# Gathers and scatters on GpSimd issued singly, one behind each pair of its multiplications, in a fused MoE, attention and MoE kernel

## What was changed

On GpSimd, each group's eight gathers for the next one were issued as four behind head 3 and four behind head 6, and its eight scatters as two behind each of heads 12 to 15. Now one gather follows each of the two `normalise` calls of heads 3, 4, 6 and 7, and one scatter each of the two of heads 12 to 15. On VectorE the second addition of the gathered rows moves from head 7 to head 8. Work and transfers are the same in number and size.

```diff
+GATHER_HEADS = (3, 4, 6, 7)
@@ VectorE, attention_group
                         if h == 5:
                             add_half(a + 1, 0)
-                        if h == 7:
+                        if h == 8:
                             add_half(a + 1, 1)
@@ GpSimd
+            def gather_one(g, t, c):
+
+                if t % 2 == 0 and c == 0:
+                    pool.wait_ge(add_step, 4 * (2 * g + t // 2))
+                    pool.sem_inc(pool_passed, 1)
+                at = g * TILES + t
+                p.indirect_dma_start(got_at[2 * (t % 2) + c], None, y_rows[0:MT * P, :],
+                                     bass.IndirectOffsetOnAxis(ap=row_u[:, c, at:at + 1], axis=0)).then_inc(s_got, 16)
+
+            def scatter_one(r, t, t0, c):
+                p.indirect_dma_start(x_slots, bass.IndirectOffsetOnAxis(ap=slot_u[:, c, t0 + t:t0 + t + 1], axis=0),
+                                     xn_at[t], None).then_inc(s_scatter[scatter_part(r)], 16)
+
@@ GpSimd, attention_group
                 for h in range(2, NH):
-                    head(a * NH + h)
-                    if route:
-                        q, r = lr_pair(a - 1), RB + a - 1
-                        if h == 2:
-                            ln_rstd(q, lr_call(a - 1), TILES)
-                        if h == NH - TILES:
-                            routed(r, TILES)
-                        if h >= NH - TILES:
-                            scatter(r, (h - (NH - TILES),), (a - 1) * TILES, xn_at)
+                    H = a * NH + h
+                    for c in range(2):
+                        normalise(H - 1 + c, 1 - c)
+                        if sums and h in GATHER_HEADS:
+                            gather_one(a + 1, GATHER_HEADS.index(h), c)
+                        if route and h >= NH - TILES:
+                            if h == NH - TILES and c == 0:
+                                routed(RB + a - 1, TILES)
+                            scatter_one(RB + a - 1, h - (NH - TILES), (a - 1) * TILES, c)
+                    if route and h == 2:
+                        ln_rstd(lr_pair(a - 1), lr_call(a - 1), TILES)
                     if sums:
                         q = la_pair(a + 1)
-                        if h == 3:
-                            gather_half(a + 1, 0)
-                        if h == 6:
-                            gather_half(a + 1, 1)
                         if h == 10:
                             ln_rstd(q, la_call(a + 1), TILES)
```

## The computation

```python
def _L0_attn_ref(x, W_K, W_Q, W_V, W_O):       # 16 heads of 128
    scores = jnp.einsum('biph,biqh->biqp', k, q)
    masked = scores * mask - 1e10 * (1.0 - mask)
    attn = softmax(masked / sqrt(d_head), axis=-1)
    z = jnp.einsum('biqp,biph->biqh', attn, v)
    return jnp.einsum('df,bqf->bqd', W_O, z_flat)

def _L0_ffn_ref(x, gate_up_proj, down_proj, router_w):   # 8 experts, hidden 176, top 2
    probs = softmax(h @ router_w.T)
    vals, idx = lax.top_k(probs, 2)            # normalised to a sum of 1
    # for each expert: y = silu(gate) * up @ dp.T;  out += combine * y

x = x + 0.5 * ffn(layernorm(x))
x = x + attn(layernorm(x))
x = x + 0.5 * ffn(layernorm(x))
```

## Where the time went without the edit

| | |
|---|---|
| time, median of 3 (lowest to highest) | 1745.28 us (1744.3 to 1745.38) |
| profiled execution, its own time | 1745.1 us |
| its span | 1743.3 us |
| mean granted clock of TensorE | 0.963 |
| busy: TensorE, VectorE, ScalarE, GpSimd | 1556.7, 1047.1, 776.6, 560.5 us |
| GpSimd's multiplications (L1342, 512) | 248.4 us, 505 ns each |
| GpSimd's gathers (L1328, 92) | 91.0 us, 990 ns each |

### Its profile

One profiled execution on the slowest core, in us unless ns is written; L12 is line 12 of the kernel. 1 busy time (PEld: TensorE's weight loads), 2 busy tenths in 40 slices (PEclk: granted clock), 3 DMA queues, 4 the chain that ended last, 5 costly groups with the idle time before them and its releaser, 6 DMA issues.

```text
span 1743.3 us, 32406 instructions
## 1 busy us (share of the span) xinstructions
PE 1556.7 (89%) x10304; PEld 1428.9 (82%) x10304; DVE 1047.1 (60%) x3520; ACT 776.6 (45%) x2213; POOL 560.5 (32%) x828
## 2 busy tenths in 40 slices
PE   5497992999999999999999999999999999559992
PEld 5487991889888888988888888898888999458992
DVE  6777664455556565565655555565565555577785
ACT  1343553444444444444444444444444444325551
POOL 2765002322232333333233333223323223210175
PEclk9998995999999999999999999999999999779996
DMA  6392433000000000000000000000000101133485
GB/s 237 108 302 78 127 110 133 13 13 2 1 25 1 25 13 14 19 13 20 7 19 14 13 19 19 13 7 19 16 10 26 30 30 42 41 112 110 135 250 170
DMA packets 71568, 102.65 MB, mean 59 GB/s; under 512 B 9328, under 2 KB 59120, under 8 KB 71408
## 3 DMA queue, kind: packets, MB, share of 16 engines
q1 hardware_dynamic: 39536, 48.14, 9.0%
q0 software_dynamic: 12288, 33.57, 6.1%
q10 hardware_dynamic: 19584, 18.88, 3.1%
HBM read 58.48 MB, written 42.07 MB: 58 GB/s over the span
## 4 chain that ended last, share of the span: by engine, by line
PE 72%; DVE 14%; POOL 6%; issue 5%; ACT 2%; DMA 1%; DVEq 0%; SPq 0%; POOLq 0%; ACTq 0%
PE bank L428 16%; PE bank L429 15%; PE bank L430 15%; PE bank L564 6%; PE bank L582 5%; PE bank L571 5%; PE bank L563 3%; POOL hi_plain L1328 3%; PE bank L583 3%; POOL area L1342 2%; PE bank L474 1%; PE bank L441 1%; PE bank L504 1%; DVE wall_lo L876 1%; PE bank L451 1%
## 5 line engine op out<-in xcount | busy, mean ns | idle before, releaser
L1342 POOL TENSOR_TENSOR area<-area,rsum 128x128 f32<-128x128 f32 (+1 forms) x512 | 248.4, 505 | 769.7 <-DVE rsum L1162 769.5
L691 ACT ACTIVATE area<-bank 128x512 f32<-128x512 f32 (+1 forms) x528 | 283.1, 538 | 440.6 <-PE bank L430 230.4
L428 PE MATMUL bank<-wall_hi,xhi 128*128 128x256 f32 (+2 forms) x1088 | 357.6, 329 | 20.4 <-DVE xlo L1074 20.0
L783 ACT ACTIVATE area<-area,nmax 128x128 f32<-128x128 f32 (+1 forms) x512 | 228.0, 447 | 257.4 <-DVE nmax L1156 257.4
L1168 DVE COPY area<-bank 128x384 f32<-128x384 f32 x256 | 142.6, 557 | 326.0 <-PE bank L571 325.1
L430 PE MATMUL bank<-wall_hi,xlo 128*128 128x256 f32 (+2 forms) x1088 | 322.4, 296 | 0.0
L429 PE MATMUL bank<-wall_lo,xhi 128*128 128x256 f32 (+2 forms) x1088 | 321.6, 296 | 0.0
L1156 DVE CUSTOM_DVE_ANT_0 area<-bank,causal 128x128 f32<-128x128 f32 (+1 forms) x512 | 162.6, 355 | 136.5 <-PE bank L564 134.5
L428 PEld LDWEIGHTS bank<-wall_hi,xhi 128*128 128x128 f32 (+1 forms) x1088 | 209.5, 193 | 29.1 <-issue 26.9
L428 PE MATMUL bank<-xhi,wall_hi 128*128 128x512 f32 x512 | 213.4, 417 | 8.1 <-DVE xlo L1139 5.3
L429 PEld LDWEIGHTS bank<-wall_lo,xhi 128*128 128x128 f32 (+1 forms) x1088 | 210.1, 193 | 0.1
(11 more groups left out here) (147 smaller groups left out, 2860.4 us busy)
## 6 DMA issues: line engine op xcount, KB each, us to landing
area<-x_slots SPq DMA_DIRECT2D x144, 128.0 KB
y_rows<-area ACTq DMA_DIRECT2D x72, 256.0 KB
lo_plain<-ffn_w_dram SPq DMA_DIRECT2D x16, 608.0 KB, 6.9
resid<-x_dram SPq DMA_DIRECT2D x8, 512.0 KB, 7.4
lo_plain<-qk_w_dram SPq DMA_DIRECT2D x8, 512.0 KB
lo_plain<-vo_w_dram SPq DMA_DIRECT2D x8, 512.0 KB, 7.3
out_dram<-resid SPq DMA_DIRECT2D x8, 512.0 KB, 3.3
x_slots<-causal SPq DMA_DIRECT2D x17, 128.0 KB
```

Source lines behind the costliest of these rows:

```text
L428: mm(out_, a_hi, b_hi, start=start, stop=False, **kw)
L691: copy = lambda o, i: nc.scalar.activation(o, i, ACT.Copy)
L783: nc.scalar.activation(prob[b][:, cs], prob[b][:, cs], ACT.Exp, bias=nmax[:, b, i:i + 1], scale=-1.0, accum_out=psum_e[:, b, i:i + 1]).the ...
L1342: p.tensor_tensor(prob[b][:, cs], prob[b][:, cs], rsum[:, b, i:i + 1].to_broadcast([P, w]), ALU.mult).then_inc(norm_done, 1)
```

## Measured

New time over old: 0.9884, so faster.

The changed kernel took 1724.6 us (median of 4 runs, 1723.87 to 1725.76) beside 1745.33 us for the kernel before (4 runs on the same chip): ratio 0.9884, 95% interval 0.9869 to 0.9899. That is 20.7 us less, where 12.4 us less was forecast (1732.9 us, range 1729 to 1740). The mean granted clock, 0.963 before, is 0.964 after.

A forecast was written before the change was run, and what follows sets the result against it. The prediction took TensorE to bound the attention stage. Removing its waits behind four gathers (7 us) and behind addition with `topk_a` (5.4 us) summed to 12.4 us, so 1732.9 us, range 1729 to 1740.

The forecast's parts named there:

- first kind of stall: TensorE waits on GpSimd's multiplications, 8.6 us, at head 3 behind four gathers; forecast gain 7 us over seven groups.
- that of the second: TensorE waits on VectorE's copy of the turned probabilities, 6.4 us, at head 7; forecast gain 5.4 us over six groups.
- TensorE bounds the stage, so a removed wait comes off the end: Attention stage: TensorE idles only in short waits of about 1,100 us; waits removed shorten the end, other GpSimd work is hidden.
- A row of four gathers holds one multiplication back by about 1.3 us: GpSimd at head 3: gathers about 1.25 us apart make the next multiplication about 1.3 us late; one per gap delays nothing.
- 3.1 to 4.7 us that the prediction gives for an ordinary pair: GpSimd: an ordinary multiplication pair was said to start this long after the last one.
- Price of 1.0 us per row of four, 7 groups: Head 3: TensorE waits up to 1.0 us behind the four gathers; seven groups gather, so 7 us gained.
- Price of 0.9 us for addition and `topk_a` together, 6 groups: Head 7 on VectorE: parting add_half (1.90 us) from topk_a (about 1.7 us) gains 0.9 us per group, 5.4 us.
- The row of four at head 6 costs nothing: GpSimd at head 6: the gathers already fit, so splitting them gives nothing.
- Splitting the pairs of scatters gives nothing: GpSimd's pairs of scatters already fit, so issuing them singly gains nothing.
- transfers between two multiplications might hold them: GpSimd: 56 transfers between multiplications might each hold the second, or VectorE, 0.3 us beyond slack: +17 us.
- The strongest way to a slower end: 56 transfers, each holding a multiplication or VectorE 0.3 us beyond slack: +17 us, 1749.5 us; gaps of 3.1 us speak against it.

## Review

### Why the direction and the two main places were right and the size too small

The kernel took 1724.6 us in place of 1745.3, 20.7 us less; 12.4 us less had been forecast. **Main cause of the outcome:** two held-up steps in TensorE's softmax chain went. With the second addition of gathered rows moved from head 7 to head 8 alone the kernel took 1734.32 us (ratio 0.994); with the four gathers of head 3 issued singly over heads 3 and 4 alone, 1734.41 us (0.994). From head to head the first is worth 9.1 us, the second 8.5 us, and the gathers of head 6 in the first group 1.05 us: 18.6 us together, and with 0.1 us given back elsewhere the 18.5 us by which the attention stage became shorter. Of the 8.3 us beyond the forecast, 1.5 come from the price of the first kind of stall (8.5 for 7), 3.7 from that of the second (9.1 for 5.4), 1.05 from the first group's head 6 (less the 0.1 given back), and 2.2 from outside the stage, whose cause is open. The stage alone would have given 1726.8 us, below the range too.

- *TensorE bounds the stage, so a removed wait comes off the end:* right. The period between two heads fell to 8.88 us wherever a wait went, and each fall stayed to the end of the stage, in the changed kernel and with either half alone.
- *A row of four gathers holds one multiplication back by about 1.3 us:* right in place and mechanism. The row held GpSimd 4.9 us, each transfer 0.95 to 1.11 us with 0.3 us between them, and the multiplication behind it began with no idle time, 5.1 us after the end of the one ahead. With one gather between the two it began 3.8 us after that end, which gives the 1.3 us. (The 3.1 to 4.7 us that the prediction gives for an ordinary pair are also GpSimd's idle time from the end of one pair, not from start to start.) The Trainium skill, page "DMA: Bandwidth & Descriptors", section "Anatomy of one DMA — SWDGE (gpsimd) path", calls descriptor generation "small, variable" and says that one can emit many descriptors before the incremental cost shows. In this trace the time on the issuing engine is not small for indirect transfers of 128 rows: 0.95 to 1.11 us of GpSimd for each, beside 2.7 us from issue to landing, and the measurement decides. The trace does not say how much of it is descriptor generation. What delayed the multiplication was the 1.25 us per transfer on GpSimd, and not the landing, for it began as soon as the last transfer left the engine.
- *Price of 1.0 us per row of four, 7 groups:* too low, **the step that failed**, together with the next. It was taken from the longest named wait (1.0 us). From start to start the stall costs 1.2 us, 8.5 us in 7 groups. An idle time begins in the trace at the modelled end of the matmul before it, and in a full stream the next one starts 0.16 us sooner than that; 0.05 us more are lost behind the stall. Over the 20 stalls that went, 4.4 us of loss stood in the profile as busy time of TensorE, whose busy time in the stage fell by 4.7 us for the same matmuls. The Trainium skill, page "Perfetto Trace Analysis", section "Identifying the Most-Contended Engine", says that the busy share of matmuls is not a good measure of how close a kernel is to TensorE's roofline, because pipelined instructions look smaller in the trace. In this profile too busy time misleads, but the other way: it held 4.4 us of stall of a gain of 18.5.
- *Price of 0.9 us for addition and `topk_a` together, 6 groups:* too low by the same error and by more. There are two stalls in that head, in one group of 0.73 us (on VectorE) and 0.20 us (on GpSimd) by name and 1.4 us together from head to head; on average 1.5 us, 9.1 us in sum. The forecast had one of the two. The trace of the kernel before had shown it: the first multiplications of heads 7 and 8 were 10.3 us apart instead of 8.88. With the addition cut in two, half in head 7 and half in head 8, the excess of that head fell from 1.4 us to 0.4, and the kernel took 1736.98 us (0.996): the work beyond the slack is paid one for one. TensorE's stall on VectorE went from that head, and one of 0.16 us on GpSimd stayed, which with its 0.22 unnamed is the 0.4 us.
- *The row of four at head 6 costs nothing:* wrong for one of seven groups. In groups 1 to 6 the router's matmuls stretch that head to 10.67 us and the row fits; the first group has no router there, so its head took 9.93 us instead of 8.88, and 1.05 us came back. The waits had been read from 400 us on, and the stage begins at 308, so two stalls of the first group, at 339 us (0.97 us, behind the row of head 3) and 367 us (0.82 us, behind that of head 6), were not seen; the one at head 3 was in the forecast by its count of seven groups, the one at head 6 was not.
- *Splitting the pairs of scatters gives nothing, and transfers between two multiplications might hold them:* the first right, the second did not come. With two gathers or scatters in a row behind each head's second multiplication the kernel took 1724.71 us, the same as with single issue. The strongest way to a slower end, 0.3 us for each of 56 transfers, is seen nowhere: all periods outside the three places moved by 0.1 us in sum. (Its time was added up wrong as well: 17 us more than 1732.9 are 1749.9 us, not 1749.5.)
- *What stays open:* the stage accounts for 18.5 us and the times for 20.7. The rest lies before and behind the stage, where nothing was changed. In the five profiled executions of kernels with a change the span outside the stage was 1.2 to 3.8 us shorter than in that of the kernel before, with the same code there. That execution was a long one for its kernel: it took 1745.1 us, and 8 other runs of the same kernel 1742.9 to 1745.4 us, so part of the rest may be spread between executions. The uncertainty of the ratio is 2.6 us either way. What is left over has no cause shown.

### What to carry to other kernels

Price a stall of a pipelined TensorE from the period of the loop with and without it (10.09 against 8.88 us here), not from the idle time that the trace names: the named waits held 14.1 of 18.5 us here. On an in-order engine in a softmax chain, ask of each inserted block whether it ends before the next step's input is there: here blocks that fit cost nothing, and what stuck out was paid in full, so a long block is to be cut, or parted from its neighbour, until each piece fits. Count every group, the first above all: its heads lacked the work that hid a block in the others here.

### What the runs showed of the hardware

- An indirect transfer of 128 rows holds GpSimd for 0.95 to 1.11 us and the next one in a row starts 1.25 to 1.4 us after it began; it made no difference whether it stood between two multiplications or behind both (1724.6 and 1724.71 us).
- A stall of TensorE cost 1.18 us from start to start where 0.96 us of idle time were recorded: 0.16 us in the modelled tail of the matmul ahead of it and 0.05 us in late starts behind it. Over the stalls that each half of the change took away the difference was 0.24 us each (7 and 12 stalls).
